# One fused rotation-and-transformer-block kernel on eight cores: the loads put in order of use, the modulation computed in two parts, and all side work beside the pivots dealt out anew

## The chip, the cores and the metric

The kernel runs on all eight cores of one Trainium2 chip as one program. The time is the device time of the slowest core, in microseconds (us); lower is better. Each core has a tensor engine (PE), a vector engine (VectorE, DVE in the profile), a scalar engine (ScalarE, ACT), a GpSimd engine (POOL) and a sync engine (SyncE, SP) that here only issues transfers. Each of the five runs its own list of instructions in order and waits for the others by semaphores.

## The reference, cut to what matters

Two stages, on x of 2 x 1024 x 288 with one conditioning vector `cond` of 288 per batch. The weights are inputs.

```python
U, _ = jnp.linalg.qr(P)                       # P: 288 x 64
A = skew(silu(cond) @ W.T + b)                # 64 x 64, antisymmetric
z = x @ U
x = x + (z @ expm(A) - z) @ U.T

mod = silu(cond) @ w_mod + b_mod              # 288 -> 6 * 288
sh_msa, sc_msa, g_msa, sh_mlp, sc_mlp, g_mlp = split(mod, 6)
xn = ln(x) * (1 + sc_msa) + sh_msa
q, k, v = heads(xn @ w_qkv + b_qkv)           # 16 heads of 18
q, k = ln(q, g_q), ln(k, g_k)
o = softmax(q @ k.T * 18 ** -0.5) @ v
x = x + g_msa * (o @ w_proj + b_proj)
xn2 = ln(x) * (1 + sc_mlp) + sh_mlp
x = x + g_mlp * (gelu(xn2 @ w1 + b1) @ w2 + b2)
```

## The kernel before, in words

**The split.** A core owns 256 tokens. It also holds the other tokens of its batch, 1024 in all, as keys and values. No core talks to another; every core loads its own copy of all weights.

**The chain.** The QR factor is found without a QR: PE forms Z = P'P (64 x 64), and 64 pivot steps eliminate Z (the "z side") and, a little behind, a second matrix M (the "m side", from the top 64 rows of P). The pivots go in 8 blocks of 8 (`BLK`), a block takes 11 slots (`CYCLE`), and the m side runs 4 slots late (`M_LAG`). VectorE carries the chain: at the start of a block it copies the block's columns out of PSUM (`load_z`, L1624), then does per pivot a reciprocal (L1639), a product (L1648) and a subtraction (L1658), and as many for the m side (L1668 to L1711). ScalarE adds a root (L715) and a row (L722) per pivot, and copies each block's own columns: `own_z` (L701) for the z side, `own_m` (L709, L710) for the m side. When a block's z pivots are done, PE turns the block's columns into rows (L1078, L1080), VectorE copies these out (`keep_z_rows`, L1722), PE updates the rest of Z with them (L1084, L1085), VectorE masks the next block (`spread_z`, L1611) and PE spreads it over 64 partitions (`rep_z`, L1065). The next block's `load_z` can then run. The same follows for M four slots later (L1090 to L1096, `rep_m` L1069). After 8 blocks VectorE makes `W_sb` (L1841), and three small products with it (L1358, L1362, L1365) end the stage.

**The side work.** All else that does not need W runs beside the pivots: silu of `cond`; the modulation on PE (`modulation`, L1106, with two bias rows at L1111, and `modulation_columns`, L1119, which turns rows into columns); the basis means (L1142); the sums of the qkv weight over each head on VectorE (`weight_sum`, L1744) and their use on POOL (`centre_heads`, L530, L532); splitting x into a high and a low half (`high_x`, L739 to L743, the low half by an accumulating DMA from POOL, `low_x`, L492); the scaled weights (`modulated_weights`, L799 to L804, and `low_w`); token sums (L751, L752) and token means (L1160); the shifted bias (`shifted_bias`, L1170); the 12 parts of the rotation's angles (`angles`, L1231); 14 parts of coordinates (L1134, L1136) and 14 of basis weights (L1187); the skew matrix (L1239 to L1247) and 12 rounds of its exponential (`expm_round`, L1256 to L1280), each of which needs ScalarE to copy its result out; and 126 "input passes" (`input_weights`, L1210, L1213), 18 pieces of 7 passes. ScalarE also scales w1 (L870, L726), w_proj (L877) and w2 (L889).

**What sets the order.** Every engine's list is written out by hand. SyncE issues the loads (L374 to L423) in one sequence, with waits between some of them. On PE, `beside_elimination(b)` puts fixed work between `rep_m(b)` and `update_z(b)`; `GAPS` and `ROUND_GAPS` say how many short parts `gap(n)` deals out, in order, at each of the six places of a block and behind each exponential round (`EXPM_BLOCKS`, `EXPM_TRIPS`). On ScalarE and VectorE each piece has a slot number; in the kernel before, this number counts 10 slots a block (`BESIDE*b + k`, and slot 11 of a block has none). POOL's list puts `inverse_rows(b)` (L546 to L554), which needs block b's pivots, between its pieces of side work. Behind the chain PE fills its waits with the input passes that are left: `fill(5)` behind each of the three products, `fill(8)` behind the first rotation.

**Behind W** come the K matrix, the rotation of x, queries, keys and values, the attention (softmax exponentials at L1012), the projection and the MLP.

## Time and profile before

| | us |
|---|---|
| median of 3 runs | 227.55 (227.29 to 228.89) |
| the profiled execution, own time | 228.63 |
| its span, first to last instruction (slowest core, core 4) | 226.8 |
| spans of the other seven cores | 222.4 to 224.9 |
| PE busy | 177.7 (78%) |
| VectorE busy | 152.4 (67%) |
| ScalarE busy | 130.9 (58%) |
| POOL busy | 67.7 (30%) |
| DMA packets | 16.26 MB |

The page cuts the span into 40 slices of 5.67 us, with a digit of busy share each; the clock row is what the throttle granted to PE. A timeline row is: start, duration, engine, line, operation, output from input, shapes, count of like instructions taken together, and in brackets the idle time just before it with what ended it. A waits row is: who waited for whom, total us, times, longest. All rows are of core 4.

### The profile page before, as it was taken

How to read it: one execution, taken by the hardware profiler on the slowest of the kernel's cores; microseconds unless marked ns; L12 is line 12 of the kernel's file. 1: busy time of each engine (PE TensorE's matmuls, PEld its weight loads, DVE VectorE, ACT ScalarE, POOL GpSimd, SP SyncE). 2: the span in 40 equal slices, each digit the busy share in tenths (PEclk: the TensorE clock that was granted, in tenths of full speed). 3: DMA queues.
4: the chain of work that ended last, by engine and by line, in shares of the span. 5: the costliest groups of instructions: out<-in, count | busy, mean ns of one | idle time of the engine just before them, and what ended most of it. 6: DMA issues, size and time to landing. Idle time of an engine off the chain costs nothing.

```text
span 226.8 us, 4543 instructions; the slowest of 8 cores (222.4 to 226.8 us)
## 1 busy us (share of the span) xinstructions
PE 177.7 (78%) x1377; PEld 100.7 (44%) x1377; DVE 152.4 (67%) x799; ACT 130.9 (58%) x362; POOL 67.7 (30%) x159
## 2 busy tenths in 40 slices
PE   1527247778952999979989899969989999868990
...
PEclk9999999999995555555587999999999999999986
...
GB/s 30 211 255 290 219 218 229 190 60 113 244 271 74 28 52 119 107 5 39 4 1 20 0 3 0 1 0 3 0 3 0 4 4 6 0 0 3 0 29 31
DMA packets 8840, 16.26 MB, mean 72 GB/s; under 512 B 2080, under 2 KB 6603, under 8 KB 8524
## 3 DMA queue, kind: packets, MB, share of 16 engines
...
q8 instruction: 13, 0.21, 0.4%
q14 instruction: 15, 0.12, 0.2%
...
## 4 chain that ended last, share of the span: by engine, by line
PE 34%; SPq 23%; DVE 15%; ACT 10%; issue 9%; DMA 4%; POOL 2%; POOLq 0%; ACTq 0%; DVEq 0%
SPq L392 10%; PE ps L1210 5%; SPq L374 5%; PE ps L1452 4%; DMA a_mod<-in_w 4%; PE ps L1596 4%; PE ps L1588 3%; SPq L401 3%; SPq L376 2%; PE ps L1438 2%; ACT a_prob L1012 2%; PE ps L1256 2%; PE ps L1134 1%; PE ps L1187 1%; PE ps L1426 1%
## 5 line engine op out<-in xcount | busy, mean ns | idle before, releaser
L1012 ACT ACTIVATE a_prob<-ps 128x1024 f32<-128x1024 f32 x32 | 31.4, 1027 | 10.2 <-PE ps L1438 10.2
L1452 PE MATMUL ps<-a_prob,a_x 128*32 128x256 f32 x256 | 20.2, 391 | 1.0 <-POOL a_x L649 0.8
L1210 PE MATMUL ps<-a_wh,a_x 128*128 128x288 f16 x72 | 20.9, 354 | 0.0
L722 ACT ACTIVATE r_rows<-z_blk,inv_root 64x9 f32<-64x9 f32 (+3 forms) x64 | 18.1, 286 | 0.0
L715 ACT ACTIVATE inv_root<-z_rcp 64x1 f32<-64x1 f32 x64 | 12.5, 195 | 9.8 <-DVE z_rcp L1639 9.2
L726 ACT ACTIVATE a<-ps 128x288 f32<-128x288 f32 (+7 forms) x28 | 10.4, 387 | 8.5 <-PE ps L1213 5.7
L1658 DVE SCALAR_TENSOR_TENSOR z_blk<-z_prod,z_rcp,z_blk 64x63 f32<-64x63 f32 (+6 forms) x56 | 13.8, 246 | 0.9
L1438 PE MATMUL ps<-a_mod 64*128 64x256 f16 x128 | 13.7, 273 | 0.8 <-DVE a_mod L1951 0.6
L1711 DVE SCALAR_TENSOR_TENSOR m_blk<-m_prod,m_rcp,m_blk 64x64 f32<-64x64 f32 (+6 forms) x56 | 13.5, 241 | 0.4
L1668 DVE SCALAR_TENSOR_TENSOR m_pos<-m_blk 64x9 f32<-64x9 f32 (+7 forms) x63 | 10.0, 158 | 4.2 <-ACT m_blk L710 3.1
L1210 PE MATMUL ps<-a_wh,a_prob 128*128 128x288 f16 x36 | 12.7, 353 | 0.0
L1311 PE MATMUL ps<-ident 128*128 128x128 f32 x98 | 12.4, 277 | 0.0
L1648 DVE TENSOR_TENSOR z_prod<-z_blk 64x63 f32<-64x63 f32 (+6 forms) x56 | 10.8, 193 | 1.9 <-ACT z_blk L701 1.9
L1311 PEld LDWEIGHTS ps<-ident 128*128 128x128 f32 x98 | 11.6, 192 | 0.8 <-issue 0.7
L1675 DVE TENSOR_TENSOR m_rest<-r_rows,m_blk 64x9 f32<-64x9 f32 (+7 forms) x63 | 9.5, 152 | 2.9 <-ACT r_rows L722 2.9
L1681 DVE SCALAR_TENSOR_TENSOR w_rows<-m_pos,m_rest 64x9 f32<-64x9 f32 (+7 forms) x63 | 10.0, 159 | 2.2
L1695 DVE TENSOR_TENSOR m_prod<-m_blk,w_rows 64x64 f32<-64x64 f32 (+6 forms) x56 | 11.1, 197 | 0.0
L1639 DVE RECIPROCAL z_rcp<-z_blk 64x1 f32<-64x1 f32 x64 | 9.7, 152 | 1.1
...
L546 POOL TENSOR_TENSOR inv_sq<-inv_root 64x8 f32<-64x8 f32 x8 | 2.5, 315 | 24.5 <-ACT inv_root L715 24.4
L1210 PEld LDWEIGHTS ps<-a_wh,a_x 128*128 128x128 f16 x72 | 7.6, 112 | 4.3 <-issue 0.6
L1106 PE MATMUL ps<-a_mod,silu 96*32 96x288 f32 x36 | 6.2, 687 | 4.2 <-DMA a_mod<-in_w_mod 4.2
...
## 6 DMA issues: line engine op xcount, KB each, us to landing
...
a_x<-in_x_t SPq DMA_DIRECT2D x1, 1024.0 KB, 13.6
...
```

The lines of the kernel that those rows point to most:

```text
L374: sp.dma_start(to[:, 0:2, :], src[0:2 * P128, :].rearrange("(c p) n -> p c n", p=P128)).then_inc(signal, 16)
L392: sp.dma_start(Pt_two[D * r:D * r + D, :], P_t).then_inc(rows_loaded, 16)
L715: act.activation(inv_root[:, s:s + 1], z_rcp[:, s:s + 1], ACT.Sqrt).then_inc(z_root, 1)
L722: act.activation(r_rows[:, b % 2, k, k:BLK + 1], z_blk[:, b % Z_SLOTS, k, k:BLK + 1], ACT.Copy, scale=inv_root[:, s:s + 1]).then_inc(r_row ...
L1012: act.activation(prob[:, n % SLOTS, :], ps[:, slot:slot + 2, :].rearrange("p a q -> p (a q)"), ACT.Exp, scale=HD ** -0.5).then_inc(exp_don ...
L1210: pe.matmul(to, xs[:, c, tokens], w[:, c, cols], start=(pas == 0), stop=False)
L1311: pe.matmul(ps[:, bank, 0:P128], ident[:, :], ident[:, :], start=True, stop=True)
L1438: mm = pe.matmul(ps[:, 2 * (n % 2) + e, OWN * h:OWN * h + OWN], k_op[rows, 2 * u + h, tile(t)], q_op[rows, 2 * u + h, :], start=True, stop ...
L1452: mm = pe.matmul(ps[32 * h:32 * h + 32, 4 + u // 2, OWN * (u % 2):OWN * (u % 2) + OWN], v_op[:, t, HG * u + h, :], prob[:, n % SLOTS, at:a ...
L1658: dve.scalar_tensor_tensor(out=rest, in0=z_prod[:, 0:n, 0:n + 2], scalar=z_rcp[:, s:s + 1], in1=rest, op0=ALU.mult, op1=ALU.subtract, reve ...
L1695: dve.tensor_tensor(m_prod[:, 0:n, 0:n], m_blk[:, k + 1:BLK + 1, k:k + 1].broadcast_to([D, n, n]), w_rows[:, k:k + 1, k + 1:BLK + 1].broad ...
L1711: dve.scalar_tensor_tensor(out=rest, in0=m_prod[:, 0:n, 0:n], scalar=m_rcp[:, s:s + 1], in1=rest, op0=ALU.mult, op1=ALU.subtract, reverse1 ...
```

## The change

- **Loads.** w_mod comes in two pieces: the columns of the first two of its six blocks (`sh_msa`, `sc_msa`), then, after wqkv, xT and x_own, the rest; then W_fold. The rows of b_mod and the other small rows follow. The small DMAs that write rows into `w_h` and `x_h` come first among those that wait; w1 and w_proj wait until PE has done the second part of the modulation; then come the fold, w2, the gate rows and the bias rows `cb`.
- **Modulation in two parts.** `FIRST_MOD` with its columns in PE's block 0. `LAST_MOD` (`sh_mlp`, `sc_mlp`, `g_msa`, `g_mlp`, with the bias rows) in block 3, behind `cb_kept`, its columns in block 4. ScalarE's copy of it and VectorE's columns get slots of their own (39 and 50). `late_rows` and `cb_rows` lie in memory of `kc_sq`, so the first piece copied out of the input passes no longer waits for the gate and bias rows.
- **`own_z` moves from ScalarE to VectorE**, behind `spread_z`.
- **Slots.** A slot number is now the real slot (0 to 91). All pieces of ScalarE and VectorE have new ones: the weight sums 6, 9 and 10 (before 11 to 13 of the old count), the modulated weights 8 to 13, high x 15 to 32, token sums 14 to 26, the first coordinates' copies 42 and 44, `keep_low` and `keep_skew` 49, the scaled w1, w_proj and w2 44 to 65.
- **PE.** Token means move to block 2; angles, coordinates and basis weights are dealt out over blocks 2 to 4; 88 instead of 78 input passes lie within the chain. Exponential rounds stand in blocks 4 to 7 as 2, 3, 2, 2 beside the pivots and 1, 1, 1 in the trips between blocks. Behind the chain the fills are 6, 3, 2 and what is left of the piece, instead of 5, 5, 5, 8.
- **POOL.** Centring of the basis and its low half come first; `low_w` and `low_x` come behind `inverse_rows(1)`; the low halves of w1, w_proj and w2 behind `inverse_rows(4)` and `(5)`; the memsets of v, q and k and the gate's bias behind `inverse_rows(7)`.

```diff
-GAPS = ((0, 0, 0, 0, 0, 0), (0, 1, 1, 3, 1, 1), (0, 1, 1, 3, 1, 1), (3, 1, 1, 3, 1, 1), (0, 2, 2, 2, 2, 2)) + ((0, 2, 2, 3, 2, 2),) * 3
-EXPM_BLOCKS = (range(0, 2), range(3, 6), range(7, 9), range(10, ROUNDS))
-EXPM_TRIPS = (2, 6, 9)
-ROUND_GAPS = (3, 5, 7, 12)
+WEIGHTS_AT = (8, 8, 9, 10, 10, 13)
+HIGH_X_AT = (15, 17, 23, 25, 27, 32)
+WSUMS_AT, BIAS_AT, LATE_MOD_AT = 21, 26, 39
+Z0_AT, MEANS_AT, ANGLES_AT = (42, 44), 29, 38
+PT_AT, PW_AT, HIGH_PW_AT, LOW_AT, SKEW_AT = 37, (49, 61, 74), 75, 49, 49
+SCALE_SLOTS = (44, 45, 48, 51, 52, 53, 54, 55, 62, 65)
+EXPM_SLOTS = (50, 53, 59, 59, 61, 66, 66, 70, 76, 79, 80, 84)
+COLUMNS_AT, WEIGHT_SUM_AT, LATE_COLUMNS_AT, LOW_MEANS_AT, GAINS_AT = 7, (6, 9, 10), 50, 31, 48
+GAPS = ((0, 0, 0, 0, 0, 0),
+        (0, 0, 0, 0, 0, 0),
+        (0, 0, 3, 3, 0, 0),
+        (3, 2, 3, 1, 4, 1),
+        (0, 0, 4, 1, 0, 0),
+        (1, 4, 2, 0, 0, 3),
+        (3, 2, 2, 2, 0, 2),
+        (4, 0, 3, 2, 3, 0))
+ROUNDS_BESIDE, ROUNDS_IN_TRIP, ROUND_GAPS = (0, 0, 0, 0, 2, 3, 2, 2), (0, 0, 0, 0, 1, 1, 1, 0), (6, 13, 0, 0, 3, 5, 8, 12)
+BEFORE_ROUNDS = (0, 0, 0, 10, 0, 0, 4, 0)
...
-            sp.dma_start(w_mod_sb, w_mod.rearrange("(c p) n -> p c n", p=KC)).then_inc(mod_loaded, 16)
-            for r, blk in enumerate((G_MSA, G_MLP)):
-                sp.dma_start(bm_rows[0:1, r, :], b_mod[H * blk:H * blk + H].partition_broadcast(1)).then_inc(bmrow_loaded, 16)
-            three(xT, x_t, xt_loaded)
+            wm, early = w_mod.rearrange("(c p) n -> p c n", p=KC), 2 * H
+            sp.dma_start(w_mod_sb[:, :, 0:early], wm[:, :, 0:early]).then_inc(mod_loaded, 16)
             three(wqkv, w_qkv, wqkv_loaded)
...
             low_basis()
+            centre_basis()
+            low_centred_basis()
             inverse_rows(0)
-            centre_basis()
             for c in range(3):
                 centre_heads(c)
+            inverse_rows(1)
+            low_w()
             low_x()
-            low_centred_basis()
-            inverse_rows(1)
...
             for slot in range(CHAIN_SLOTS):
                 b, k = divmod(slot, CYCLE)
                 if slot == 0:
-                    own_z(0)
                     own_m(0)
...
-                if k == BLK + 1 and b + 1 < BLOCKS:
-                    own_z(b + 1)
-                if k < BESIDE:
-                    beside_elimination(BESIDE * b + k)
+                beside_elimination(slot)
...
                 if b == 0:
                     basis_means()
-                    modulation(7, MOD_BLOCKS, cols_psum)
-                elif b == 1:
-                    modulation(6, (G_MSA, G_MLP), gate_psum, True)
-                    modulation_columns()
-                elif b == 2:
+                    modulation(7, FIRST_MOD, mod_loaded)
+                    modulation_columns(0)
+                if b == 1:
                     weight_sums()
-                elif b == 3:
+                if b == 2:
                     shifted_bias()
...
+                if b == 3:
+                    pe.wait_ge(cb_kept, 1)
+                    modulation(6, LAST_MOD, late_mod_loaded)
+                if b == 4:
+                    modulation_columns(1)
+                gap(BEFORE_ROUNDS[b])
+                if b == 2:
+                    token_means()
+                if b == 4:
+                    lower_half()
+                if b == 4:
+                    gap(2)
+                    skew_matrix()
+                    gap(1)
+                first = sum(ROUNDS_BESIDE[:b]) + sum(ROUNDS_IN_TRIP[:b])
+                for n in range(first, first + ROUNDS_BESIDE[b]):
+                    expm_round(n)
+                    gap(ROUND_GAPS[b])
...
-            fill(5)
+            fill(6)
...
-            fill(5)
+            fill(3)
...
-            fill(5)
+            fill(2)
...
-            fill(8)
+            fill(-done[0] % A0_PASSES)
...
+            def own_z(b):
+
+                wait(dve, wplus_step, 5 * (b - Z_SLOTS + 1))
+                both = ps[0:D, 0, 0:2 * D].rearrange("p (s c) -> p s c", s=2)[:, :, BLK * b:BLK * b + BLK]
+                dve.tensor_copy(z_blk[:, b % Z_SLOTS, :, BLK:BLK + 2].rearrange("p a s -> p s a"), both).then_inc(z_own, 1)
```

## Rows read from the trace of the kernel before

**Rows 1.** The page's part 2: PE's busy tenths, its granted clock, the moved GB/s.
```profile
PE   1527247778952999979989899969989999868990
...
PEclk9999999999995555555587999999999999999986
...
GB/s 30 211 255 290 219 218 229 190 60 113 244 271 74 28 52 119 107 5 39 4 1 20 0 3 0 1 0 3 0 3 0 4 4 6 0 0 3 0 29 31
```
**Rows 2.** Timeline of VectorE: the eight block starts, one row copy, the end.
```profile
7.39 0.22 DVE L1624 COPY z_blk<-ps 64x64 f32<-64x64 f32 x1 [0.20 <-PE ps L1065]
...
22.14 0.21 DVE L1624 COPY z_blk<-ps 64x64 f32<-64x64 f32 x1
...
43.20 0.22 DVE L1624 COPY z_blk<-ps 64x64 f32<-64x64 f32 x1
...
53.98 0.34 DVE L1722 COPY z_rows<-ps 8x192 f32<-8x192 f32 x1
...
56.07 0.21 DVE L1624 COPY z_blk<-ps 64x64 f32<-64x64 f32 x1
...
70.80 0.21 DVE L1624 COPY z_blk<-ps 64x64 f32<-64x64 f32 x1
...
88.43 0.21 DVE L1624 COPY z_blk<-ps 64x64 f32<-64x64 f32 x1
...
105.70 0.22 DVE L1624 COPY z_blk<-ps 64x64 f32<-64x64 f32 x1
...
118.14 0.21 DVE L1624 COPY z_blk<-ps 64x64 f32<-64x64 f32 x1
...
129.27 0.22 DVE L1841 SCALAR_TENSOR_TENSOR W_sb<-W_plus,signs 64x64 f32<-64x64 f32 x1
```
**Rows 3.** Waits of VectorE over the span.
```profile
DVE z_rows L1722 <- PE ps L1080: 8.1, 4, 3.3
...
DVE w_sum L1744 <- DMA a_w<-in_b_qkv: 5.3, 1, 5.3
...
DVE m_pos L1668 <- ACT m_blk L710: 3.1, 2, 1.7
```
**Rows 4.** Timelines of PE and VectorE: the first user of three big loads.
```profile
16.16 3.11 PE L1106 MATMUL ps<-a_mod,silu 96*32 96x288 f32 x24 [4.15 <-DMA a_mod<-in_w_mod]
...
29.80 0.75 DVE L1744 TENSOR_REDUCE w_sum<-a_w 128x32 f32<-128x576 f32 x1 [5.35 <-DMA a_w<-in_b_qkv]
...
40.93 0.66 PE L1231 MATMUL ps<-a_prob,silu 96*32 96x128 f32 x8 [2.53 <-DMA bf<-in_b_fold]
```
**Rows 5.** Timeline of PE: one row of each kind of side work, and of a turn.
```profile
34.72 1.17 PE L1111 MATMUL ps<-bm_rows,ones 1*32 1x288 f32 x4
35.82 1.44 PE L1119 MATMUL ps<-ident,a 128*128 128x4 f32 x6
...
43.09 1.51 PE L1231 MATMUL ps<-a_prob,silu 96*32 96x128 f32 x24
...
60.02 3.10 PE L1170 MATMUL ps<-a_w,shift_wide 128*32 128x288 f32 x18
...
63.48 0.63 PE L1134 MATMUL ps<-a_x,p_h 128*64 128x512 f16 x1
63.90 0.48 PE L1134 MATMUL ps<-a_x,p_l 128*64 128x512 f16 x1
64.32 0.39 PE L1078 MATMUL ps<-ident,z_blk 64*8 64x64 f32 x4
...
98.02 0.69 PE L1256 MATMUL ps<-a_expm,scaled_i 64*64 64x128 f32 x2 [1.40 <-ACT a_expm L726]
98.50 0.63 PE L1280 MATMUL ps<-a_expm 64*64 64x64 f32 x4
```
**Rows 6.** One step of the chain that ended last: five input passes.
```profile
113.69 1.31 PE ps L1210 x5
```
**Rows 7.** Timeline of ScalarE: the first scaling of w1.
```profile
62.68 1.16 ACT L870 ACTIVATE w_h<-a_mod 128x1152 f16<-128x1152 f32 x1 [2.19 <-DMA a_mod<-in_w]
```

More of the change, by code:

```diff
@@ L1215, in _ @@
             passes = iter(range(A0_PASSES * len(A0)))
+            done = [0]
             def fill(n):
-                for _, i in zip(range(n), passes):
+                for i in itertools.islice(passes, n):
                     input_weights(i)
+                    done[0] = i + 1
             def angles(part):
```

282 lines of the change are left out of this document (142 added, 140 removed).

## The prediction

> **What bounds the kernel now.** I read the page's 40 slices first: which engine is full, and where [rows 1]. PE is at 9 from 57 to 62 us, at 5 and 2 up to 74, and at 9 in most slices from there to 125; its granted clock goes from 9 to 5 tenths at 68 us and comes back only at 113. Next I read VectorE's timeline for the copy that opens each block [rows 2], because this engine carries the pivots and W_sb ends the chain. The starts are 7.39, 22.14, 43.20, 56.07, 70.80, 88.43, 105.70 and 118.14, W_sb is at 129.27: eight blocks of 14.8, 21.1, 12.9, 14.7, 17.6, 17.3, 12.4 and 11.1 us. (Block 2, numbered from 0, starts at 43.20.) The last block has no turn to wait for and shows what the pivots alone cost, 11.1. So 8 x 11.1 = 89 of the 121.9 us are pivots, and 33 us are waits of three kinds: block 0 and 1 lose 3.6 and 9.9 to loads, blocks 3 to 5 lose 3.6, 6.5 and 6.1 to PE, the rest little. The waits of VectorE name them [rows 3]: the head sums wait 5.3 for the qkv weight, the row copies 8.1 in four for PE's turn, the m pivots 3.1 for ScalarE's own columns.
>
> The load waits come from order: the modulation starts when w_mod is in, 16.16; the head sums at 29.80 when wqkv is in, third in the sequence; the angles at 40.93, behind W_fold [rows 4].
>
> PE's waits come from how much lies between `rep_m` and `update_z`. In the block that starts at 56.07 the first side work begins at 60.02 and the turn at 64.32 [rows 5]: 4.3 us of room. The rows are wanted about 9.4 after a block's start: 53.98 - 43.20 = 10.8 in block 2 [rows 2], less some 1.4 that I take as its share of the four waits [rows 3]. What is dealt into the 4.3 beyond that delays the block one for one.
>
> Prices at PE's lower level (1.2 GHz) [rows 5, 6]: a modulation 3.1 whatever its number of groups (16.16 to 19.27 [rows 4]), bias rows 1.1, columns 1.44, shifted bias 3.1, an angle part 1.51 / 3 = 0.5, a coordinate part 0.42 (63.48 to 63.90), an exponential round 98.02 to 99.13, about 1.05, an input pass 1.31 / 5 = 0.26. At the upper level I halve these (an estimate; the coordinate products' own rows go from 0.63 to 0.48 when the engine speeds up at about 63.4, a fixed part included). The clock row stands at 9 before 66 us, yet the products up to 63.48 still take 0.63; I go by durations there.
>
> **The change part by part.** I give each block a new length.
>
> *Loads.* By the GB/s row the first three slices of 5.67 us move 0.17, 1.20 and 1.45 MB [rows 1]. Before w_mod's first part stand some 0.12 MB, the part is 0.65, wqkv with its three copies of the remainder 1.2. The bytes to the end of the first part, 0.77, are through at about 8.5, to the end of wqkv, 1.96, at about 13.7; w_mod before (2.1 MB by the same count) had its first user at 16.16, about 2 later than its bytes, so I take 10 to 12 and 14 to 16. W_fold is now last of the big ones and lands at about 46 to 48, against 40.9; its first user, the angles, comes in block 2's trip at about 48.5, so this may just fit.
>
> *Block 0.* Modulation 12.0 to 15.1, two copies on ScalarE 0.65, columns 1.44: 17.2. VectorE now waits for these columns at slot 7, with the last pivot of the block and all that follows queued behind it; slot 6's head sum ahead of it waits for wqkv under the same cover. Columns' additions and the pivot are done at about 18.3, the turn takes 2.9 (before: 16.16 + 3.1 to the next start at 22.14), and one head sum, 0.75 [rows 4], lies in it: next start at 22.1, as before.
>
> *Block 1.* The 5.3 wait and the second modulation with its bias rows and columns (3.1 + 1.1 + 1.4) leave it. Pivots 11.1, the own columns of Z now copied by VectorE (0.2, by the like copy of 0.22 [rows 2]; the ScalarE copy that goes was waited for only when ScalarE was late), one head sum 0.7, and the wait for `own_m` on ScalarE, which stays: 1.4 (half of the 3.1 in two [rows 3]). 13.5 against 21.1: this is the gain.
>
> *Block 2.* Shifted bias 3.1 and token means 0.5 fit 4.3, but the token means wait on ScalarE for the last token sums and three angle parts lie in the trip: 14.1 against 12.9.
>
> *Block 3.* It takes the second modulation with bias rows, 4.2, and 13 parts: six of angles 3.0 and seven of coordinates 3.0. That is 10.2 in a room of 4.3 to 4.5. At the lower level the block would be 18.5; with the clock up at about 60 us, as before at 63.4, the excess is about halved or gone: 14.7, as before. I take 14.7; the ends are 18.5 and 13.
>
> *Block 4.* ScalarE's order decides. `keep_low` is at slot 49, fifth in the block, behind two coordinate copies and five passes over w1 at 1.06 each (62.68 to the next at 63.74; one is 1.16 long [rows 7]), beside root and row of each pivot: it comes at +10.0. PE then still has the skew matrix, two rounds, seven parts and the turn, 6.6, so the rows come at +16.6 instead of 9.4. With own columns and head work, 11.3 + 7.2 + 0.7 = 19.2 (16.3 at the upper level, 20.4 at worst) against 17.6. So this block loses.
>
> *Block 5.* 3 rounds and 16 passes, 3.2 + 4.2 = 7.4, 3 over the room, and 0.6 of hand-overs with ScalarE: 14.9 against 17.3 (11.8 at the upper level).
>
> *Block 6.* 2 rounds and 23 passes, 8.1, with the clock coming back within it, as it did at 113: 13.8 against 12.4 (12.0 to 15.3).
>
> *Block 7.* 2 rounds and 28 passes, at the upper level 4.7: hidden, 11.3 (15.8 at the lower level).
>
> The sum: 7.4 + 14.7 + 13.5 + 14.1 + 14.7 + 19.2 + 14.9 + 13.8 + 11.3 = 123.6 for W_sb, against 129.3: 5.7 earlier. Before to after, blocks 1, 5 give 10.0 and blocks 2, 4, 6 take 4.2.
>
> *Behind the chain.* Ten passes fewer, 10 x 0.26 at most, half of that at the upper level, and they lie beside waits for VectorE and ScalarE; the fills become 11 instead of 15 in that stretch. I take -0.3, with ends -1.2 and +0.5: the last is the memsets of POOL, which now stand behind `inverse_rows(7)`, close to W_sb; their cover is that v, q and k are needed only after the rotation. *POOL's* other moves cost nothing as long as `low_x`, which waits for high x at slot 32 and stands ahead of `inverse_rows(2)`, does not hold back a block: `inverse_rows` is wanted only four blocks later. *SyncE*: w1 is held for the second modulation (to about 58 us); its 1.15 MB at the 0.19 below need some 6, and its first use is at slot 44, about 65: a wait of up to 3 on ScalarE, as the 2.19 before [rows 7], is inside block 4's upper end. Behind the same wait stand the fold, which POOL needs for the skew matrix, w2, gate and bias rows, all wanted later. PE's new wait for `cb_kept` (slot 26) is over when block 3 comes. The first piece of the input passes is freed of the gate and bias rows; it did not wait there long.
>
> 228.63 (the profiled execution; its span is 226.8) - 5.7 - 0.3 = 222.6. That execution stands 1.1 above the median of 227.55, so on the median's scale the sum is 221.5. I predict 222.0.
>
> **Rivals.**
>
> *PE stays at the lower level from block 3 to the end of the chain (slower).* The place is the 10.2 us of block 3 and the 28 passes of block 7. For it: from 74 to 113 us PE's row is at 9 in six of seven slices and the clock at 5 in all [rows 1], so being full did not bring it back. Against it: it came up at 63.4 and again at 113, both with PE dense. Then block 3 is 18.5, block 6 15.3, block 7 15.8: 9.8 more, W_sb 133.4, time 232.5, or 231.3 on the median's scale. It decides if the level at 110 us is still the lower one.
>
> *PE rises in block 3 and stays up (much faster).* Denser work might hold the clock where it was let go at 68. Blocks 4, 5 and 6 then are 16.3, 11.8 and 12.4: 7.4 less, W_sb 116.2, time 214. For it: it fell at 68 where PE stood at 5 and 2, behind a slice at 9 [rows 1]. Against it: block 4's wait for `keep_low` leaves PE as idle as that again, at 66 to 74.
>
> The Trainium skill bears on this rival: "TensorE: Matmul & The Clock Gate", section "Part 1: The HAM clock gate (the 'warmup' mystery)", says that the throttled rate is the default and that activity of the array lifts it. By that rule a denser chain would be a faster one, and the time 214. The trace of before agrees at 68 and does not agree from 74 to 113 us, where nearly all slices are full and the clock stays at 5 tenths [rows 1].
>
> *The loads do not land in the order of issue (no change).* All go out on 16 engines at once. If wqkv shares them with xT and lands at 19 to 20, the head sum at slot 6 holds VectorE, and with it the pivots of block 0, by about 5: 227. For it: before, wqkv's user came 13.6 after w_mod's [rows 4] with 2.6 MB to load in between, 0.19 MB a us, and that would already put the 1.2 MB at 16.5 to 18.5. Against it: the first slices move more [rows 1].
>
> **How the numbers follow.** Forecast 0.46, PE low to the end 0.21, PE up throughout 0.17, loads late 0.16. The forecast's own range, from the ends above, is 218 to 226. The range that holds 8 of 10 takes in the fast rival and most of the slow one's approach: 213 to 231. About 1%, 2.3 us, is what a measurement of this kernel can tell. Below 225.3: 0.42 of the forecast, all of the fast rival, 0.01 of the late loads, 0.60. Within 1%: 0.04 of the forecast, 0.12 of the late loads, 0.03 of the slow rival, 0.19. Above: 0.18 of the slow rival and 0.03 of the late loads, 0.21.
>
> **What would show it.** Right: the second block start at about 22, the third at 35 to 36 instead of 43.2; no wait of the head sums for wqkv over 2; block 4 the longest, with the row copy's wait for PE at its end and `keep_low` late on ScalarE; W_sb at 122 to 125. Wrong: a third block start after 38 (the loads); a block 3 of 18 or a clock row at 5 in the slices of block 7 (the slow rival); block 5 under 12.5 (the fast one). It would also be wrong if the stretch behind W_sb, 97.5 us of the span, changed by over 1.5.

## The result and the profile after

| | before | changed |
|---|---|---|
| median, us | 227.5 (226.38 to 236.09, 20 runs) | 228.82 (227.42 to 229.73, 20 runs) |
| ratio to before | | 1.0052, 95% interval 1.0027 to 1.0076 |
| span of the profiled execution, slowest core | 226.8 | 225.9 (core 5; the others 222.6 to 225.9) |

The kernel is no faster: half a per cent slower, inside the 1% that was called no change. Forecast were 222.0 and a gain. The two profiled executions compare the other way round: the changed kernel's took 227.65, 1.2 below its median, that of before 228.63, 1.1 above its own. All rows of "after" below are of core 5, its slowest.

The page's slices, with the clock as in [rows 1]: PE is at 6 or more in every slice from 40 us to the end of the chain, but the clock still goes to 5 at 73 us and is not at 9 again before 130.

```profile
PE   0583183777996699797998999968979999887991
...
PEclk9999999999999555555566799999999999999999
```

VectorE's timeline, the eight block starts and the end, as in [rows 2]:

```profile
7.50 0.22 DVE L1650 COPY z_blk<-ps 64x64 f32<-64x64 f32 x1 [0.20 <-PE ps L1074]
...
24.02 0.21 DVE L1650 COPY z_blk<-ps 64x64 f32<-64x64 f32 x1
...
36.95 0.21 DVE L1650 COPY z_blk<-ps 64x64 f32<-64x64 f32 x1
...
51.70 0.21 DVE L1650 COPY z_blk<-ps 64x64 f32<-64x64 f32 x1
...
68.33 0.21 DVE L1650 COPY z_blk<-ps 64x64 f32<-64x64 f32 x1
...
88.21 0.22 DVE L1650 COPY z_blk<-ps 64x64 f32<-64x64 f32 x1 [0.40 <-PE ps L1074]
...
103.73 0.21 DVE L1650 COPY z_blk<-ps 64x64 f32<-64x64 f32 x1
...
119.36 0.21 DVE L1650 COPY z_blk<-ps 64x64 f32<-64x64 f32 x1
...
131.00 0.22 DVE L1878 SCALAR_TENSOR_TENSOR W_sb<-W_plus,signs 64x64 f32<-64x64 f32 x1
```

Block 2 starts 6 us before the 43.20 of [rows 2]; block 5 starts as late as before, and W_sb is at 131.0 instead of 129.27. So the loads gave what was sought, and it is gone 51 us later. VectorE's waits, as in [rows 3], say to whom:

```profile
DVE z_rows L1748 <- PE ps L1089: 16.5, 5, 5.1
...
DVE w_sum L1770 <- DMA a_w<-in_b_qkv: 1.4, 1, 1.4
```

The wait for wqkv is 1.4 instead of 5.3; the wait for PE's turn is 16.5 instead of 8.1. (A block's turn is PE's two products that turn its columns into rows, its trip the steps from there to the next block's work.)

One core is not enough here. Core 4 of before, on which all rows ahead of the prediction lie, had the latest block 2 of the eight. This table has the block lengths as means over all cores, from the same copies in each core's timeline (L1624 and L1841 before, L1650 and L1878 after). The runs of the next section are in it too; all but the first are the changed kernel with an edit.

| run | block 0 | 1 | 2 | 3 | 4 | 5 | 6 | 7 | W_sb at |
|---|---|---|---|---|---|---|---|---|---|
| before | 15.4 | 18.4 | 12.9 | 14.8 | 17.6 | 17.3 | 12.5 | 11.5 | 127.7 |
| changed | 16.8 | 12.9 | 14.6 | 16.4 | 19.7 | 15.4 | 15.1 | 11.6 | 129.7 |
| e1, token means behind the turn | 16.6 | 12.9 | 13.5 | 16.5 | 19.6 | 15.1 | 15.1 | 11.5 | 128.3 |
| e2, first w1 scalings earlier | 16.6 | 12.9 | 14.2 | 16.6 | 20.0 | 16.1 | 15.2 | 11.5 | 130.4 |
| e3, ten passes out | 16.6 | 12.9 | 14.2 | 16.4 | 19.6 | 15.4 | 13.1 | 12.1 | 127.7 |
| e4, xT before wqkv | 21.9 | 12.9 | 14.6 | 16.5 | 19.6 | 15.1 | 15.1 | 11.4 | 134.4 |
| e6, 30 products | 16.9 | 12.9 | 14.0 | 16.8 | 20.8 | 16.1 | 14.8 | 11.4 | 131.1 |
| e7, 16 products | 16.6 | 12.9 | 14.6 | 16.4 | 19.3 | 16.1 | 15.2 | 11.6 | 130.1 |
| e8, e7 with e1 | 16.6 | 13.1 | 13.5 | 16.7 | 19.2 | 16.0 | 15.2 | 11.6 | 129.2 |
| e9, `own_z` on ScalarE | 17.0 | 13.0 | 15.2 | 17.9 | 19.6 | 15.8 | 16.2 | 11.4 | 133.4 |
| e10, all scalings later | 16.8 | 12.9 | 14.2 | 16.6 | 17.3 | 18.7 | 15.3 | 11.5 | 130.6 |
| e11, modulation out of block 3 | 16.9 | 12.9 | 15.5 | 12.6 | 20.7 | 15.4 | 14.8 | 11.5 | 127.8 |
| e12, e11 with e2 | 16.6 | 12.9 | 15.6 | 12.4 | 22.8 | 16.1 | 14.9 | 11.5 | 130.2 |
| e13, w1 loaded and scaled early | 16.6 | 12.9 | 15.1 | 18.0 | 17.8 | 15.0 | 15.0 | 11.6 | 129.5 |
| e14, w1 loaded early | 16.5 | 13.0 | 15.5 | 17.3 | 19.7 | 15.1 | 14.6 | 11.4 | 130.6 |
| e15, w1 behind the low half of x | 16.7 | 12.9 | 15.7 | 12.5 | 25.3 | 14.9 | 15.3 | 11.6 | 132.3 |
| e16, additions of one head | 15.1 | 13.3 | 14.2 | 16.5 | 19.7 | 15.0 | 15.1 | 11.5 | 127.9 |

(Times are medians of all executions, ratios leave out the disturbed ones, in which some cores run long, and as core 7 was disturbed in e13's profiled execution its row is the mean of cores 0 to 3.)

From before to changed: blocks 1 and 5 give 5.5 and 1.9; blocks 0, 2, 3, 4 and 6 take 1.4, 1.7, 1.6, 2.1 and 2.6. W_sb is 2.0 later. Cores of one kernel differ by up to 1.6 in block 2 (13.2 or 14.8) and 2.4 in block 6, so differences of under 0.5 in these two columns are not read. Behind W_sb some 0.6 comes back: from W_sb to the first softmax exponential 20.1 us on core 5 (131.00 to 151.07) against 20.7 (129.27 to 150.00).

### The profile page after: what moved, and what is told of

Read it like the earlier page. It is cut to its first block, busy times and chain, and to the rows that moved or that the text cites. A ratio compares the mean times of both kernels' runs of the same rounds, so it can differ in the third digit from the quotient of the medians.

```text
span 225.9 us, 4552 instructions; the slowest of 8 cores (222.6 to 225.9 us)
## 1 busy us (share of the span) xinstructions
PE 178.1 (79%) x1383; PEld 103.8 (46%) x1383; DVE 154.7 (68%) x808; ACT 130.3 (58%) x355; POOL 67.9 (30%) x159
## 3 DMA queue, kind: packets, MB, share of 16 engines
q0 software_dynamic: 1504, 2.73, 10.4%
## 4 chain that ended last, share of the span: by engine, by line
PE 47%; DVE 29%; ACT 9%; issue 6%; DMA 4%; SPq 3%; POOL 1%; POOLq 0%; ACTq 0%; DVEq 0%
PE ps L1221 7%; PE ps L1471 4%; DMA a_w<-in_b_qkv 4%; PE ps L1616 3%; PE ps L1608 3%; DVE m_blk L1737 3%; PE ps L1270 3%; DVE w_rows L1707 2%; PE ps L1457 2%; ACT a_prob L1021 2%; DVE m_pos L1694 2%; PE ps L1445 2%; DVE z_blk L1684 2%; PE ps L1396 2%; DVE m_rest L1701 2%
## 5 line engine op out<-in xcount | busy, mean ns | idle before, releaser
L1021 ACT ACTIVATE a_prob<-ps 128x1024 f32<-128x1024 f32 x32 | 31.4, 1027 | 10.4 <-PE ps L1457 10.4
L723 ACT ACTIVATE inv_root<-z_rcp 64x1 f32<-64x1 f32 x64 | 12.1, 193 | 12.5 <-DVE z_rcp L1665 12.2
L734 ACT ACTIVATE a<-ps 128x288 f32<-128x288 f32 (+6 forms) x26 | 9.7, 389 | 15.8 <-PE ps L1224 8.0
L1684 DVE SCALAR_TENSOR_TENSOR z_blk<-z_prod,z_rcp,z_blk 64x63 f32<-64x63 f32 (+6 forms) x56 | 14.3, 256 | 0.9
L1737 DVE SCALAR_TENSOR_TENSOR m_blk<-m_prod,m_rcp,m_blk 64x64 f32<-64x64 f32 (+6 forms) x56 | 14.1, 252 | 0.4
L1748 DVE COPY z_rows<-ps 8x192 f32<-8x192 f32 x7 | 2.4, 344 | 16.5 <-PE ps L1089 16.5
L1221 PE MATMUL ps<-a_wh,a_prob 128*128 128x288 f16 x36 | 13.3, 369 | 0.0
L1324 PE MATMUL ps<-ident 128*128 128x128 f32 x98 | 12.4, 277 | 0.0
L1694 DVE SCALAR_TENSOR_TENSOR m_pos<-m_blk 64x9 f32<-64x9 f32 (+7 forms) x63 | 10.4, 165 | 2.7 <-ACT m_blk L718 1.6
L1707 DVE SCALAR_TENSOR_TENSOR w_rows<-m_pos,m_rest 64x9 f32<-64x9 f32 (+7 forms) x63 | 10.6, 169 | 2.2
L1324 PEld LDWEIGHTS ps<-ident 128*128 128x128 f32 x98 | 11.6, 192 | 0.8 <-issue 0.7
L1701 DVE TENSOR_TENSOR m_rest<-r_rows,m_blk 64x9 f32<-64x9 f32 (+7 forms) x63 | 10.7, 169 | 0.7 <-ACT r_rows L730 0.7
L1721 DVE TENSOR_TENSOR m_prod<-m_blk,w_rows 64x64 f32<-64x64 f32 (+6 forms) x56 | 10.1, 180 | 0.0
L1674 DVE TENSOR_TENSOR z_prod<-z_blk 64x63 f32<-64x63 f32 (+6 forms) x56 | 9.6, 172 | 0.0
## 6 DMA issues: line engine op xcount, KB each, us to landing
a_x<-in_x_own SPq DMA_DIRECT2D x1, 1152.0 KB, 17.6
```

The source lines that it names most:

```text
L723: act.activation(inv_root[:, s:s + 1], z_rcp[:, s:s + 1], ACT.Sqrt).then_inc(z_root, 1)
L1021: act.activation(prob[:, n % SLOTS, :], ps[:, slot:slot + 2, :].rearrange("p a q -> p (a q)"), ACT.Exp, scale=HD ** -0.5).then_inc(exp_don ...
L1221: pe.matmul(to, xs[:, c, tokens], w[:, c, cols], start=(pas == 0), stop=False)
L1324: pe.matmul(ps[:, bank, 0:P128], ident[:, :], ident[:, :], start=True, stop=True)
L1684: dve.scalar_tensor_tensor(out=rest, in0=z_prod[:, 0:n, 0:n + 2], scalar=z_rcp[:, s:s + 1], in1=rest, op0=ALU.mult, op1=ALU.subtract, reve ...
L1694: dve.scalar_tensor_tensor(out=m_pos[:, k:BLK + 1], in0=m_blk[:, k, k:k + 1].broadcast_to([D, BLK + 1 - k]), scalar=0.0, in1=row, op0=ALU. ...
```

## The experiments

**e4: what the order of the loads is worth.**

```diff
-            three(wqkv, w_qkv, wqkv_loaded)
-            sp.dma_start(wqkv[BIAS_ROW:BIAS_ROW + 1, 2, :], b_qkv.partition_broadcast(1)).then_inc(wqkv_loaded, 16)
             three(xT, x_t, xt_loaded)
+            three(wqkv, w_qkv, wqkv_loaded)
+            sp.dma_start(wqkv[BIAS_ROW:BIAS_ROW + 1, 2, :], b_qkv.partition_broadcast(1)).then_inc(wqkv_loaded, 16)
```

> The changed kernel with xT loaded before wqkv again (the first part of w_mod stays first). This prices the order of the loads. If the lead of 4.2 us that the changed kernel has at block 2's start (mean over cores) comes from that order, block 1 and 2 start 5 to 6 us later (about 29 and 42) as the head sums wait for wqkv at about 20 instead of 16. Theory A: nothing behind absorbs it, W_sb about 134.5, time 233 to 234. Theory B: PE's list, which is then the bound, has time for the same parts while VectorE waits; time 230 to 231.

Measured 235.46, ratio to before 1.0317 (1.0242 to 1.0391). The wait of the head sums, in the waits of VectorE on its slowest core:

```profile
DVE w_sum L1770 <- DMA a_w<-in_b_qkv: 6.7, 1, 6.7
```

Block 0 is 5.1 longer, every other block as long as in the changed kernel within 0.3, and W_sb 4.8 later: theory A holds, with a time 1.5 above its 233 to 234. Nothing behind absorbs an early delay, and the lengths of the later blocks do not hang on when the chain gets there, so what blocks 2, 3, 4 and 6 gained in length has causes of its own. That a gain is kept does not follow from this; e1, e10 and e11 show where it is and where not.

**e1: token means behind block 2's turn.** PE's timeline of the changed kernel has the hold:

```profile
46.38 0.59 PE L1171 MATMUL ps<-ident,tok_sums 128*8 128x128 f32 x2 [2.56 <-ACT a L767]
```

```diff
-                if b == 2:
-                    token_means()
...
                     update_z(b, gaps[1])
+                    if b == 2:
+                        token_means()
...
```

> The changed kernel with one edit: the token means move from before block 2's turn to behind it (their copies on ScalarE and VectorE from slots 29 and 31 to 32 and 34). In the changed kernel PE waited 2.6 us for ScalarE's token sums there, and the turn behind it began at 46.9. Theory A (each block is held by its own late item, and what is taken away stays away): block 3 starts 1.5 to 2.2 us earlier (49.5 to 50.2 instead of 51.6, mean over cores) and W_sb and the time come earlier by as much: about 227.0. Theory B (PE is full from block 3 on, so a hold that goes is taken up by the next block): block 3 starts earlier, W_sb by less than 0.5, time 228.5 to 229.

Measured 228.24 (1.0023, 0.9988 to 1.0058). Block 2 is 1.1 shorter, W_sb 1.4 earlier, the time 0.6 lower. The mechanism of theory A, at half the size expected: the chain gets 1.1 of the 2.6 that PE waited. The time shows less of it than W_sb, and its interval overlaps that of the changed kernel.

**e3: ten passes out of block 6.**

```diff
-ROUND_GAPS = (6, 13, 0, 0, 3, 5, 8, 12)
-BEFORE_ROUNDS = (0, 0, 0, 10, 0, 0, 4, 0)
+ROUND_GAPS = (6, 13, 0, 0, 3, 5, 5, 12)
+BEFORE_ROUNDS = (0, 0, 0, 10, 0, 0, 0, 0)
...
```

> The changed kernel with 78 instead of 88 input passes inside the chain, as before the change: 4 fewer ahead of block 6's rounds, 3 fewer behind each of its two rounds; the copies of the pieces take slots 79, 82, 85 and 89 instead of 71, 78, 83 and 88, and the fills behind the chain are 5, 5, 5 again. In the changed kernel block 6 is 15.1 us (mean over cores) against 12.5 before. Theory A (each block is held by what stands between rep_m and its turn): 10 passes of 0.24 leave block 6, it is 12.5 to 13, W_sb 2.2 us earlier; behind the chain ten passes at the upper level, 1.2 at most, come back: time 226.6 to 227.8. Theory B (PE's whole list is the bound): block 7 or the stretch behind W_sb takes all of it back, time 228.5 to 229.5.

Measured 229.74 (1.0092, 1.0050 to 1.0133). Block 6 is 2.0 shorter, block 7 0.5 longer and W_sb 1.9 earlier, so the passes did hold block 6, as A has it. But from W_sb to the first exponential it is now 22.5 us on cores 0 and 2 instead of 20.1 and 20.8 (22.1 against 20.4 in the mean), and the time is 0.9 higher: theory B's end. Behind the chain ten passes cost 1.8, more than the 1.2 allowed for. So moving them into block 6 neither gained nor lost up to the first exponential.

**e9: `own_z` back on ScalarE.**

```diff
                 if z_trip == 1:
                     spread_z(b + 1)
-                    own_z(b + 1)
...
                 beside_elimination(slot)
+                if k == BLK + 1 and b + 1 < BLOCKS:
+                    own_z(b + 1)
...
```

> The changed kernel with the Z side's own columns copied by ScalarE again, behind the side work of slots 9, 20, 31 and so on. VectorE loses eight copies of 0.17 us. If that move was worth its cost (ScalarE is late in blocks 3 to 5), the first product of these blocks waits for the copy by 1 to 2 us each and the time is 230 to 233; if it was not, 228 to 229.

Measured 233.66 (1.0241, 1.0178 to 1.0304), with W_sb 3.8 later, 1.5 of it in block 3 and 1.2 in block 6. That move was worth 3.8 to 4.8 us in this order of ScalarE's work. The copy stands behind the side work of its slot here; in the kernel before it stood ahead of it, and no run has that place in the new order. The prediction gave the move nothing but its cost of 0.2 a block.

**e6 and e7: the clock.** Block 4 was the longest, with PE at its lower level. Both runs fill PE's holes in blocks 3 and 4 with products of the identity.

```diff
                 if b == 4:
                     gap(2)
+                    keep_clock(16, 7)
                     skew_matrix()
...
                     rep_z(b + 1)
+                    if b == 3:
+                        pe.wait_ge(mrow_step, 1)
+                        keep_clock(8, 7)
...
+                    if b == 3:
+                        keep_clock(6, 7)
```

> The changed kernel with 30 products of the identity with itself added on PE in block 3's trip and in block 4 (8, 6 and 16, where PE waited for VectorE and ScalarE), into a bank that nothing reads. In the changed kernel PE rose to its upper level at about 66, stood idle for parts of 68 to 72 and was at the lower one from 73 to 117. Theory C (the clock falls because PE is idle there, and full work would hold it): the granted clock stays at 1.0 past 74, blocks 4 to 6 are 16.5, 12.5 and 13 instead of 19.7, 15.6 and 14.9, time 220 to 223. Rival (it falls whatever PE does there): granted clock 0.5 from about 73 as before, time 228.8 to 230.

Measured 232.41 (1.0190, 1.0111 to 1.0269). Busy time and granted clock of PE by stretch (length, PE busy, clock, DMA share, GB/s), core 1 of e6:

```profile
72.00:74.00 2.00, 1.23 (x9) 1.00 1.09 359
74.00:76.00 2.00, 1.98 (x14) 1.00 1.01 121
76.00:78.00 2.00, 2.00 (x20) 1.00 0.79 27
...
86.00:88.00 2.00, 1.18 (x11) 0.94 0.61 73
90.00:92.00 2.00, 0.17 (x2) 0.50 1.10 135
```

and core 5 of the changed kernel:

```profile
72.00:74.00 2.00, 2.00 (x11) 0.59 0.99 135
74.00:76.00 2.00, 2.00 (x10) 0.50 0.80 27
...
98.00:100.00 2.00, 2.00 (x12) 0.50 0.21 24
```

So the first half of theory C is right on this core: with its holes filled PE stays at 2.4 GHz until shortly before 88 us, where the changed kernel fell between 72 and 73. The other seven cores fell to 0.50 at 74 to 77, rose again 3 to 7 us later and fell again at 90 to 92. The second half is not borne out: block 4 is 20.8 long, not 16.5. Core 1 shows why, by VectorE's copies at the start and the end of block 4 and ScalarE's copy of the lower half (of the skew matrix) between them:

```profile
67.73 0.21 DVE L1656 COPY z_blk<-ps 64x64 f32<-64x64 f32 x1
79.49 0.18 ACT L856 ACTIVATE lowT<-ps 64x32 f32<-64x32 f32 x1
86.37 0.21 DVE L1656 COPY z_blk<-ps 64x64 f32<-64x64 f32 x1
```

Behind ScalarE's copy the block takes 6.9 here; in the changed kernel, at 0.50, it takes 10.0 (78.19 to 88.21 on core 5). So the level does shorten what is PE's part. But the copy comes 11.8 after the block's start, 9.5 on this core in the changed kernel: ScalarE had waited 3.8 for PE's coordinates, behind the added products of block 3's trip (1.5 in the changed kernel). So block 4 is 18.6 on this core instead of 19.5. The sixteen products of block 4, which took 3.73 here, took 6.06 on core 4, where they stood on the path.

e7 has fewer:

```diff
+                    keep_clock(8, 7)
                     skew_matrix()
...
+                    if b == 3:
+                        pe.wait_ge(mrow_step, 1)
+                        keep_clock(4, 7)
...
+                    if b in (3, 4):
+                        keep_clock(2, 7)
                     update_m(b, gaps[4])
```

> As the run with 30 products of the identity, with fewer of them, since one took two passes and 0.25 us at the upper level, and the 16 in block 4 stood on the path for 3.7 to 6.1 us: now 4 and 2 in block 3's trip, 8 in block 4, 2 in block 4's trip. Theory C: the granted clock stays at 1.0 past 74 to about 86, block 4's tail behind the lower half takes 4.8 instead of 7.4 us, block 4 is 17 to 17.5 instead of 19.7, block 5 14 to 15; W_sb about 126.5, time 225 to 226.5. Rival D (block 4 and 5 are set by ScalarE's list, whatever PE's level): the clock is up, block 4 is 18.8 or longer and block 5 longer than 15.4, time 228 to 229.5.

Measured 229.69 (1.0059, 1.0020 to 1.0098). The clock fell at 73 to 80 us (70 to 73 in the changed kernel); on cores 0 and 4 it rose again at 77, for some 3.4 us. Block 4 is 19.3, as rival D has it. On core 0 the copy of the lower half came at 77.30, 10.0 after the block's start, about as without the products, and so on every core (9.8 to 10.0). Behind the copy the block took 8.3 and 8.5 on cores 0 and 4 and 9.4 to 10.0 on the others. So ScalarE sets when the copy comes, and PE's level how long the rest takes; that the level does not matter, as D says, is not so.

e8 has the edits of e7 and e1.

> The run before with the token means behind block 2's turn as well (that edit alone gave W_sb 1.4 us earlier and a time 0.6 us lower). If the two holds are independent, the time is 0.6 to 1.4 below that of the fewer products alone: 224 to 225.8. If what the token means give is only time in which PE waits for something else later, it equals the fewer products alone.

Measured 228.48 (1.0022, 0.9984 to 1.0059): 1.2 below e7, within the 0.6 to 1.4 of two independent holds.

**e10: what holds block 4.** ScalarE's timeline of the changed kernel ahead of that copy:

```profile
75.81 1.15 ACT L880 ACTIVATE w_h<-a_mod 128x1152 f16<-128x1152 f32 x1
76.86 1.15 ACT L734 ACTIVATE w_l<-a_mod 128x1152 f16<-128x1152 f32 x1
...
78.19 0.18 ACT L856 ACTIVATE lowT<-ps 64x32 f32<-64x32 f32 x1
```

The copy starts 9.9 us after block 4's 68.33, straight behind a scaling of w1. e10 moves all scalings behind it:

```diff
-SCALE_SLOTS = (44, 45, 48, 51, 52, 53, 54, 55, 62, 65)
+SCALE_SLOTS = (53, 54, 55, 56, 57, 58, 60, 62, 65, 67)
```

> The changed kernel with ScalarE's ten scalings of w1, w_proj and w2 later: slots 53 to 67 instead of 44 to 65, so none of them stands ahead of the copies of the lower half and of the skew matrix (slot 49) or of the first round (50). Theory D (ScalarE's list sets block 4: in the changed kernel the lower half was copied 9.9 us after the block's start, and with products of the identity in PE's hole it still was, at 10.0): the copy comes right behind PE's lower half, at +7.7, block 4 is 17 to 17.7 instead of 19.7, block 5 up to 0.5 longer; W_sb 1.5 to 2.5 earlier, time 226.5 to 227.5. Theory B (PE's list): block 4 shorter by less than 1, or given back in block 5 and 6; time 228.3 to 229.3.

Measured 230.03 (1.0102, 1.0064 to 1.0141). ScalarE's timeline of core 0, where block 4 starts at 66.92, and PE's waits of 66 to 105 us there:

```profile
74.27 0.19 ACT L856 ACTIVATE lowT<-ps 64x32 f32<-64x32 f32 x1 [0.19 <-PE ps L1253]
```

```profile
PE ps L1270 <- ACT a_expm L734: 4.8, 3, 3.6
```

The copy is at +7.4 and block 4 is 2.4 shorter, as D says; then block 5 is 3.3 longer, not 0.5, where PE waits for ScalarE's copies of the rounds' results. The scalings hold whichever block they stand in. In every run without the added products, on every core, block 4 is as long as it takes to this copy plus 10.0 to 10.4: 7.35 and 10.28 on core 4 of before, 6.5 and 10.4 on core 1 of e10, 16.7 and 10.0 on core 2 of e15. In the kernel before, ScalarE's timeline has the copy 7.4 behind the block start at 70.80:

```profile
78.15 0.19 ACT L846 ACTIVATE lowT<-ps 64x32 f32<-64x32 f32 x1
```

In the changed kernel it comes between +9.5 and +10.1, which is all of the 2.1 that block 4 lost.

**e2: the scalings earlier.**

```diff
-SCALE_SLOTS = (44, 45, 48, 51, 52, 53, 54, 55, 62, 65)
+SCALE_SLOTS = (42, 43, 50, 51, 52, 53, 54, 55, 62, 65)
```

> The changed kernel with one edit: ScalarE's first scalings of w1 move from slots 44, 45 and 48 to 42, 43 and 50, out of the stretch before the copy of the lower half (slot 49), into slots in which ScalarE waited. In the changed kernel that copy came 9.9 us after block 4's start and PE waited 2.2 us for it. Theory A: the copy comes some 0.6 us behind PE's lower half (about +7.6), block 4 is 2 us shorter (17.7 instead of 19.7), time about 226.8. Theory B: block 4 is shorter by under 1 because PE's and ScalarE's rest follows one for one, or block 5 takes it back; time 228.3 to 229. If w1 is not there yet at slot 42, ScalarE holds the last pivots of block 3 and the time is above 229.

Measured 230.9 (1.0126, 1.0056 to 1.0195). w1 was not there: ScalarE waited for it on all eight cores, by 1.7 to 4.7. Its timeline, core 1:

```profile
70.58 1.16 ACT L880 ACTIVATE w_h<-a_mod 128x1152 f16<-128x1152 f32 x1 [4.57 <-DMA a_mod<-in_w]
```

This is the last clause of the expectation: w1 is loaded into w_mod's place, so it can only come behind the second modulation. Where the wait was short (1.7 to 1.9, cores 2, 5 and 6) the copy came at +8.2 to +8.4 and block 4 was 18.6 to 18.8, where it was over 4.5 the copy came at +11.0 and later and block 4 was 21.4 to 21.6.

**e11: the second modulation out of block 3.** PE's timeline of the changed kernel, from the first instruction behind `rep_m` to the turn:

```profile
55.48 3.11 PE L1115 MATMUL ps<-a_mod,silu 96*32 96x288 f32 x24
58.51 1.17 PE L1121 MATMUL ps<-bm_rows,ones 1*32 1x288 f32 x4
...
65.46 0.40 PE L1087 MATMUL ps<-ident,z_blk 64*8 64x64 f32 x4
```

Ten us where 4.3 have room. e11 puts a third of the modulation into block 1's trip, the rest behind block 2's shifted bias, in bank 7, with e1's edit:

```diff
-                if b == 3:
-                    pe.wait_ge(cb_kept, 1)
-                    modulation(6, LAST_MOD, late_mod_loaded)
+                if b == 2:
+                    modulation(7, LAST_MOD, late_mod_loaded, range(1, NC))
...
                     rep_z(b + 1)
+                    if b == 1:
+                        pe.wait_ge(wsums_step, 2)
+                        modulation(7, LAST_MOD, late_mod_loaded, range(1))
...
```

> The changed kernel with the second part of the modulation taken out of block 3: its first third (one chunk of features) stands in block 1's trip, the rest with the bias rows behind the shifted bias in block 2, in another PSUM bank; the bias rows of b_mod are loaded ahead of W_fold for it, ScalarE's copy takes slot 33; the token means stand behind block 2's turn. Theory B in its sharper form (what the blocks 2 to 7 gained in length, 6.1 us, is the work that PE gained there: 4.3 of modulation and 10 passes of 0.24): block 1 up to 1 longer, block 2 within 0.6 of the 14.6, block 3 12.5 to 13.5 instead of 16.4; W_sb 2.5 to 4 earlier, about 126 to 127, time 225 to 226.5. Rival (the hold in block 3 is the load of W_fold or ScalarE's copies, not the modulation): block 3 above 15, time 228 to 229.

Measured 227.34 (0.9989, 0.9953 to 1.0025), 1.5 below the changed kernel. Block 3 is 12.6, block 2 15.5 as it took the work, block 4 20.7. VectorE's timeline at the start and the end of block 3:

```profile
54.01 0.20 DVE L1656 COPY z_blk<-ps 64x64 f32<-64x64 f32 x1
...
66.00 0.21 DVE L1656 COPY z_blk<-ps 64x64 f32<-64x64 f32 x1
```

The modulation was what held block 3. W_sb at 127.8 and the time fall short of the 126 to 127 and 225 to 226.5 expected: block 2 took 2.0 more than in e1, and block 4 is 1.1 longer than in the changed kernel. The latter lies on cores 1, 3, 5 and 7, where ScalarE waited 1.8 to 3.4 for w1; core 7:

```profile
70.61 1.16 ACT L880 ACTIVATE w_h<-a_mod 128x1152 f16<-128x1152 f32 x1 [3.44 <-DMA a_mod<-in_w]
```

There the copy of the lower half came at +11.4 to +13.0 and block 4 is 21.5 to 23.0; on the other four it is 19.5. e11 is the best whole version found, and it ties with the kernel before.

**e12 to e15: w1 earlier.** e12 has the edits of e11 and e2.

> The run before with ScalarE's first scalings of w1 at slots 42, 43 and 50 as well, which alone lost 2 us because w1, loaded behind the second modulation at 59.7, was not there on half of the cores. With the modulation done at about 47 and the fix rows at about 52, w1 is loaded from about 55 and there at 61. If that was the whole cause, ScalarE does not wait for w1, the lower half is copied earlier, and the time is 0 to 1.5 below the run before; if w1 is late again on some cores, it is 1 to 2 above it.

Measured 230.75 (1.0125, 1.0082 to 1.0169): w1 is late again on all cores (4.6 to 7.4), for it now waits behind the small rows. ScalarE's waits of 50 to 131 us, core 3:

```profile
ACT w_h L880 <- DMA a_mod<-in_w: 7.4, 1, 7.4
```

e13 and e14 start from e11 and issue w1 and w_proj ahead of these rows; e13 also has other slots (the last two lines).

```diff
+            sp.wait_ge(modrow_psum, 2)
+            three(w1_sb, w1, w1_loaded)
+            three(w_proj_sb, w_proj, wp_loaded)
+
             sp.wait_ge(wsums_step, 3)
...
-            sp.wait_ge(modrow_psum, 2)
-            three(w1_sb, w1, w1_loaded)
-            three(w_proj_sb, w_proj, wp_loaded)
...
-SCALE_SLOTS = (44, 45, 48, 51, 52, 53, 54, 55, 62, 65)
+SCALE_SLOTS = (36, 38, 41, 42, 43, 43, 51, 54, 62, 65)
```

> The run with the modulation out of block 3, with two more edits: SyncE issues w1 and w_proj ahead of the six small rows instead of behind them (there they waited for the token means, slot 34), and ScalarE scales w1 at slots 36, 38, 41, 42 and 43, w_proj at 51, w2 at 54, 62 and 65, instead of 44 to 65. Theory D (blocks 4 and 5 are as long as ScalarE's list in them: ten scalings of some 18 us; moved later within these blocks they made block 4 2.4 shorter and block 5 3.3 longer): with w1's 8.7 us out of them, ScalarE does not wait for w1, block 3 is up to 1.5 longer, blocks 4 and 5 together 31 to 33 instead of 36.1; W_sb at 123 to 126, time 222 to 225.5. Rival (PE's list at its lower level is the bound in blocks 4 and 5 whatever ScalarE does): blocks 4 and 5 together above 34.5, W_sb at 127 or later, time 226.5 to 228.

> The same with the order of the loads alone, ScalarE's scalings at 44 to 65 as in the changed kernel. If block 4's 20.7 (the modulation out of block 3) came from w1's late load, as ScalarE's wait of 2.0 for it on one core says, block 4 is 18.7 to 19.7 and W_sb 1 to 2 earlier, about 126 to 126.8, time 225.5 to 226.5; if not, block 4 stays above 20.3 and the time at 227 to 227.6.

e13 measured 231.38 (1.0108, 1.0030 to 1.0187), e14 231.21 (1.0152, 1.0091 to 1.0214). In e13 blocks 4 and 5 are 32.8 together, as D says (36.1 in e11, 34.9 in before). In e14 ScalarE never waits for w1 and block 4 is 19.7 again. But block 3 is 17 to 18 instead of 12.6 in both. PE's waits in e14, core 4:

```profile
PE ps L1147 <- DMA a_x<-a_x: 3.8, 1, 3.8
```

PE waits for the low half of x, by 1.1 to 4.8 on every core and nowhere in e11; its transfer now runs beside that of w1. e15 keeps them apart:

```diff
             sp.wait_ge(modrow_psum, 2)
+            sp.wait_ge(xl_ready, 32)
             three(w1_sb, w1, w1_loaded)
...
+SCALE_SLOTS = (42, 43, 43, 44, 45, 46, 51, 54, 62, 65)
```

> As the run with w1 issued ahead of the small rows, but SyncE first waits until the low half of x has landed, with which w1's load shared the engines (PE waited 1.4 to 3.8 for it, and block 3 became 18.1 and 17.3 long instead of 12.6); ScalarE scales w1 at slots 42 to 46, w_proj at 51, w2 at 54, 62 and 65. If that was the cause of block 3's length, block 3 is 12.5 to 14 again, w1 is there at about 62, blocks 4 and 5 stay near the 33.0 of the run with early scalings; W_sb 124 to 126.5, time 223 to 226. If blocks 4 and 5 go back to 36 (ScalarE's 8.7 us then stand at block 4's start), W_sb is at 127 to 129 and the time at 227 to 229.

Measured 231.57 (1.0195, 1.0145 to 1.0245): block 3 is 12.5 again, so the two transfers did collide; but w1 is now issued at 59.56 on core 1, ScalarE waits 7.2 for it there, and block 4 is 25.3 in the mean. No place for w1's load was found that costs nothing.

**e16: block 0.** Three VectorE instructions of the changed kernel, usually 0.2 long, and three of POOL:

```profile
19.93 0.93 DVE L1737 SCALAR_TENSOR_TENSOR m_blk<-m_prod,m_rcp,m_blk 64x16 f32<-64x16 f32 x1
...
23.15 0.95 DVE L1721 TENSOR_TENSOR m_prod<-m_blk,w_rows 64x4 f32<-64x4 f32 x1
...
25.61 1.21 DVE L1684 SCALAR_TENSOR_TENSOR z_blk<-z_prod,z_rcp,z_blk 64x63 f32<-64x63 f32 x1
```

```profile
19.67 1.16 POOL L551 TENSOR_TENSOR a_w<-a_w,w_sum 128x576 f32<-128x576 f32 x1
...
22.92 1.16 POOL L551 TENSOR_TENSOR a_w<-a_w,w_sum 128x576 f32<-128x576 f32 x1
...
25.57 1.16 POOL L551 TENSOR_TENSOR a_w<-a_w,w_sum 97x576 f32<-97x576 f32 x1
```

Each long one ends with an addition of POOL: 20.86 and 20.83, 24.10 and 24.08, 26.82 and 26.73. e16 leaves the addition to one head:

```diff
-                pool.tensor_tensor(wq, wq, w_sum[0:rows, c, :].unsqueeze(2).broadcast_to([rows, 32, HD]), ALU.add).then_inc(wcen_step, 1)
+                pool.tensor_tensor(wq[:, 0:1, :], wq[:, 0:1, :], w_sum[0:rows, c, 0:1].unsqueeze(2).broadcast_to([rows, 1, HD]), ALU.add).then_inc(wcen_step, 1)
```

> The changed kernel with POOL's three additions to the qkv weight (1.16 us each, 128 x 576) cut to one head of 32 (18 columns); the other 31 heads are left uncentred. In the changed kernel three instructions of VectorE that usually take 0.2 us took 0.93, 0.95 and 1.21 and ended with these additions, 0.03 to 0.1 later. Theory E (VectorE stands still while POOL's wide addition runs): the three take 0.2 to 0.3, block 0 is 1.4 us shorter (15.3 instead of 16.8, mean over cores) and block 1 0.9 shorter (12.0 instead of 12.9); W_sb 2 to 2.4 earlier, time 226.3 to 227. Rival (VectorE's durations come from its own operands, or block 0 is set by PE's turn): the blocks stay within 0.4, time 228.3 to 229.3.

Measured 227.01 (1.0010, 0.9966 to 1.0054). POOL's additions take 0.22 and none of the three VectorE instructions is over 0.4. Block 0 is 1.6 shorter, block 1 0.4 longer, W_sb 1.8 earlier: theory E for the three instructions and for block 0; block 1, which was to be 0.9 shorter, does not follow it, and why is not shown. Of W_sb's 1.8 blocks 0 and 1 give 1.2. The kernel before measured 226.52 in this series, 1.0 below its 227.5 above, so the ratio says more than the time that matches the expectation.

## Why the prediction was wrong, by its steps

The forecast had W_sb at 123.6; on the profiled core it came at 131.0. Block by block the core missed by +1.8, -0.6, +0.7, +1.9, +0.7, +0.6, +1.8 and +0.3, and 0.1 at the start, which is the 7.4. The stretch behind W_sb gave back 2.3 more than forecast, so the profiled execution came out at 227.65 instead of 222.6.

- *The loads and block 1*: right. The third block starts at 36.95 (35 to 36 forecast), wqkv is waited for by 1.4, block 1 is 12.9 (13.5). The rival of loads that land late did not happen. But the gain was counted on the core whose block 2 started latest before: block 1 was 21.1 there and 18.4 in the mean, so it gave 5.5, not 7.6.
- *Block 0* is the first term that failed. It put "one head sum, 0.75" into the turn and 14.7 as the length, and had POOL's moves cost nothing. POOL's wide additions, which came behind the long wait before and of which two now lie in this block, hold VectorE too: 1.6 of the 2.1 by which the mean missed (e16).
- *Block 2*: 14.6 in the mean for 14.1. The wait for the token sums is where the prediction had it, and was worth 1.1 (e1).
- *Block 3* is the second. The 10.2 of work was right (10.0 from 55.48 to 65.46); "I take 14.7" rested on a clock that would be up at about 60. The coordinate products in the changed trace still take 0.63 at 64.89 and 0.38 at 66.30: it came up as the work ended. On cores 2, 4 and 7, where the last product of 0.63 came 11 us into the block and not 13 or more, the block was 15.5 to 15.8, on the others 16.6 to 17.2. Without the modulation it is 12.6 (e11).
- *Block 4*: right in place and size, 19.7 for 19.2, the copy of the lower half at +9.9 for +10.0, and the experiments on ScalarE's list show that it decides (e10, e2).
- *Block 5*: 15.4 for 14.9. *Block 7*: 11.6 for 11.3, although the clock was at 0.71 in it.
- *Block 6* is the third. 13.8 counted on the clock coming back within the block; on core 5 it came back at 117, near its end, and the block was 15.6, past the upper bound of 15.3 (15.1 in the mean). On core 4, where it came back at 112, the block was 13.4; on core 2, where it stayed at 0.50 throughout, 15.8. Ten passes less make it 13.1 (e3).
- *Own columns*: "the ScalarE copy that goes was waited for only when ScalarE was late" priced the move at nothing; in this order of ScalarE's work it is late, and the move is worth 3.8 to 4.8 (e9).
- *Behind the chain*: -0.6 for -0.3 up to the first exponential. The whole stretch behind W_sb went from 97.5 to 94.9 (96.3 to 94.8 in the mean), which is past the 1.5 that the prediction named as a sign of being wrong. The rest of it lies behind the last exponential, where at 215 to 220 us the granted clock was 0.81 on core 4 of before and 1.00 on core 5 here. That the change did this is not shown: the mean of this last stretch was 34.0 in before, 32.8 here, and 33.1 to 34.5 in the edited versions.

Of the rivals the slow one came nearest: PE at the lower level through block 3 and most of 4 to 6, with 16.4, 15.1 for its 18.5, 15.3; but block 7 was 11.6, not 15.8. That price was wrong: on core 2 PE was at 0.50 for the first 10 us of block 7, and it was 11.6 there too. The fast rival did not happen by itself. Of the Trainium skill's "TensorE: Matmul & The Clock Gate", section "Part 1: The HAM clock gate (the 'warmup' mystery)", which has the throttled rate as the default and activity as what releases it, both sides can be seen: e6 agrees (1.00 at 76 to 78 on core 1, with the holes filled, where the changed kernel has 0.50), and the changed kernel at 98 to 100, 2.00 of 2.00 busy at 0.50, does not; there the measurement decides.

What stays open: why PE's clock does not rise in those full stretches (on core 5 PE was busy for 10.70 of 10.70 us from 92.9 to 103.6, at 0.50), and why block 1 grew in e16.
